# Criss-cross attention on 8 cores: unread identity transposes on TensorE at the start and where the stages change, and Wv loaded and split one group sooner

**Profiler page.** The page is one execution under the profiler, slowest core; times in us unless marked ns, Lnnn a source line. Parts: engine busy times, 40 slices in busy tenths (PEclk is TensorE's granted clock), DMA queues, the critical chain, the costliest instruction groups (busy, mean ns, idle before and its releaser), DMA issues.

```text
span 502.9 us, 11237 instructions; the slowest of 8 cores (499.6 to 502.9 us)
## 1 busy us (share of the span) xinstructions
PE 475.1 (94%) x3186; PEld 363.1 (72%) x3186; DVE 312.4 (62%) x622; ACT 222.6 (44%) x586; POOL 282.7 (56%) x295
## 2 busy tenths in 40 slices
PE   2999999999999999868999999999999999999997
PEld 1866666666666666526888888878888878888885
DVE  0355555555555555557677768676867686767773
ACT  1355656565655555544244424433443344334410
POOL 1236666666666666393665476547645764566470
PEclk9999999999999999978999999999999999999999
DMA  7999999999999998963286558655855585568222
GB/s 197 325 353 303 311 303 324 316 310 315 326 313 315 307 310 297 319 187 129 84 252 180 155 169 250 171 155 178 252 160 160 182 252 142 173 190 239 96 84 85
DMA packets 26769, 115.29 MB, mean 229 GB/s; under 512 B 3262, under 2 KB 3262, under 8 KB 16606
## 3 DMA queue, kind: packets, MB, share of 16 engines
q1 hardware_dynamic: 26710, 114.57, 73.3%
HBM read 80.94 MB, written 33.55 MB: 228 GB/s over the span
## 4 chain that ended last, share of the span: by engine, by line
PE 85%; ACT 7%; issue 5%; DMA 1%; DVE 1%; ACTq 0%; SPq 0%; DVEq 0%
PE ps_y L971 12%; PE ps_y L973 12%; PE ps_y L972 12%; PE ps_t L927 7%; PE ps_z L919 6%; PE ps_t L961 6%; PE ps_p L905 4%; PE ps_y L840 4%; PE ps_z L944 3%; PE ps_z L946 3%; PE ps_z L945 3%; ACT probs L524 3%; PE ps_y L859 3%; PE ps_y L858 3%; PE ps_y L860 3%
## 5 line engine op out<-in xcount | busy, mean ns | idle before, releaser
L451 POOL TENSOR_TENSOR x_lo<-tiles,x_hi 128x512 fp32r<-128x512 f32 x64 | 82.5, 1291 | 106.1 <-ACT x_hi L549 106.1
L971 PE MATMUL ps_y<-wv_hi,t_hi 128*128 128x512 f32 x256 | 105.9, 414 | 0.6 <-DVE t_lo L717 0.6
L559 ACT ACTIVATE t_hi<-ps_t 128x512 fp32r<-128x512 f32 x64 | 38.1, 595 | 147.9 <-PE ps_t L961 147.8
L973 PE MATMUL ps_y<-wv_hi,t_lo 128*128 128x512 f32 x256 | 100.5, 392 | 0.0
L972 PE MATMUL ps_y<-wv_lo,t_hi 128*128 128x512 f32 x256 | 99.8, 390 | 0.0
L445 POOL TENSOR_TENSOR t_lo<-tiles,t_hi 128x1024 fp32r<-128x1024 f32 x27 | 63.8, 2363 | 55.0 <-ACT t_hi L495 55.0
L457 POOL TENSOR_TENSOR xb<-tiles,gbv 128x512 f32<-128x512 f32 x64 | 82.5, 1290 | 1.2 <-DVE ost L747 1.2
L747 DVE SCALAR_TENSOR_TENSOR ost<-ps_y,scale,xb 128x512 f32<-128x512 f32 x64 | 48.0, 750 | 45.3 <-PE ps_y L973 43.8
L439 POOL COPY qk_own<-qk_row 64x128 f32<-64x128 f32 x128 | 52.1, 407 | 41.9 <-DVE qk_row L635 29.5
L712 DVE COPY row_lines<-ps_t 128x512 f32<-128x512 f32 x40 | 27.7, 692 | 68.5 <-PE ps_t L927 68.5
L919 PE MATMUL ps_z<-row_lines,joined 128*64 128x512 f32 x256 | 63.7, 619 | 0.0
(11 more groups left out here) (73 smaller groups left out, 819.9 us busy)
## 6 DMA issues: line engine op xcount, KB each, us to landing
tiles<-x_rows SPq DMA_DIRECT2D x31, 1024.0 KB, 9.9
row_sums<-ost SPq DMA_DIRECT2D x64, 256.0 KB, 7.1
tiles<-x_cols SPq DMA_DIRECT2D x16, 1024.0 KB, 9.4
tiles<-row_sums SPq DMA_DIRECT2D x15, 1024.0 KB, 7.9
out<-ost SPq DMA_DIRECT2D x15, 1024.0 KB, 6.1
row_lines<-x_lines SPq DMA_DIRECT2D x15, 512.0 KB, 11.0
row_lines<-x_lines SPq DMA_DIRECT2D x17, 256.0 KB, 10.4
tiles<-x_rows SPq DMA_DIRECT2D x4, 256.0 KB, 7.8
```

Of the source, the lines that this page charges most:

```text
L451: nc.gpsimd.tensor_tensor(x_lo[:, r, :], x_col(c, r), f32(x_hi[:, r, :]), ALU.subtract).then_inc(xcl_ok, 1)
L971: nc.tensor.matmul(bank, t_hi[:, r, l], wv_hi[:, ck, :], start=ck == 0, stop=False)
L973: last = nc.tensor.matmul(bank, t_lo[:, r, l], wv_hi[:, ck, :], start=False, stop=ck == CK - 1)
```

**Timings so far.**

| what | value |
|---|---|
| time, median of 3 | 507.31 us (505.1 to 507.5) |
| profiled execution, its own time | 504.45 us |
| its span on the slowest core (core 5) | 502.9 us (cores: 499.6 to 502.9) |
| PE busy | 475.1 us (94%) |
| DVE, POOL, ACT busy | 312.4, 282.7, 222.6 us |
| chain that ended last | PE 85%, ACT 7%, issue 5%, DMA 1%, DVE 1% |
| mean granted TensorE clock, by core | 0.986 to 0.993 |
| first matmul on x | at 9.08 us |

**Reference program.**

```python
q = jnp.einsum('oc,bchw->bohw', Wq, x) + bq[None, :, None, None]     # x: (4, 512, 128, 128), Wq: (64, 512)
k = jnp.einsum('oc,bchw->bohw', Wk, x) + bk[None, :, None, None]
v = jnp.einsum('oc,bchw->bohw', Wv, x) + bv[None, :, None, None]     # Wv: (512, 512)
energy_H = jnp.einsum('bchw,bciw->bhwi', q, k)
energy_H = jnp.where(diag, -jnp.inf, energy_H)
energy_W = jnp.einsum('bchw,bchj->bhwj', q, k)
attn = jax.nn.softmax(jnp.concatenate([energy_H, energy_W], axis=-1), axis=-1)
attn_H, attn_W = (attn[..., :h], attn[..., h:])
out = jnp.einsum('bciw,bhwi->bchw', v, attn_H)
out = out + jnp.einsum('bchj,bhwj->bchw', v, attn_W)
return gamma[0] * out + x
```

**Patch.** TensorE makes transposes of the identity into PSUM banks whose contents nobody reads: 34 before its first wait for the projection weights, then 10, 6 and 24 in the turns NR - 3, NR - 2 and NR - 1 of the row loop, 12 more in the last turn, and 6 after the first two column sums. The load of Wv is issued one turn sooner, ScalarE makes its high parts one turn sooner, and the high parts of the first column group's x are made one turn later than before.

```diff
-WV_AT = NR - 7
+WV_AT = NR - 8
 COLS_AT = NR - 6
-WV_SPLIT = NR - 4
+WV_SPLIT = NR - 5
 LATE = 2
 NATIVE = 5
+START_BUSY = 34
+END_BUSY = {NR - 3: 10, NR - 2: 6, NR - 1: 24}
...
-                if WV_SPLIT + 1 <= g < WV_SPLIT + 3:
-                    xc_high(group(NR), 2 * (g - WV_SPLIT - 1))
-                    xc_high(group(NR), 2 * (g - WV_SPLIT - 1) + 1)
+                if WV_SPLIT + 3 <= g < WV_SPLIT + 5:
+                    xc_high(group(NR), 2 * (g - WV_SPLIT - 3))
+                    xc_high(group(NR), 2 * (g - WV_SPLIT - 3) + 1)
...
+            def keep_busy(bank, count):
+                for _ in range(count):
+                    nc.tensor.transpose(bank[:, 0:P], ident[:, :], ident[:, :])
+
             pe.wait_ge(const_ok, 3)
+            keep_busy(ps_z[0], START_BUSY)
             pe.wait_ge(w_in, 16)
...
                 if project:
                     project_other(project)
+                keep_busy(ps_y[0], END_BUSY.get(g, 0))
                 if weigh and now:
                     transpose_exps(weigh)
...
                 if weigh and not now:
                     transpose_exps(weigh)
+                if g == NR - 1:
+                    keep_busy(ps_y[0], 12)
                 if energy:
                     energies(energy)
...
             column_sums(c0, 0)
             column_sums(c0, 1)
+            keep_busy(ps_y[0], 6)
 
             pe.wait_ge(stat_ok, 4)
             transpose_joined(c0, 0)
```

**Predicted.** TensorE was taken to bound both stages. 2.8 us net at the start plus 3.0 us net later (1.7 + 1.5 + 0.5 - 0.7) made 5.8 us, giving 501.6 us, range 498.5 to 505.8 us.

**After the run.** Run time went up by 0.65%.

| kernel, first chip | time |
|---|---|
| before | 506.56 us median of 8 |
| changed | 509.69 us median of 8 |
| ratio changed to before | 1.0065, 95% interval 1.0041 to 1.0089 |
| profiled execution of the changed kernel | 506.57 us, span 505.0 us (cores 501.0 to 505.0) |

The changed kernel is 0.65% slower there. On a second chip the same kernel measured 0.9976 of the kernel before (0.9960 to 0.9992). The profiled execution was the fastest of those on the first chip, 3.1 us under the median, so the profile accounts for only part of the median's loss. Some executions had cores of a die at a lower clock throughout; they are left out of all ratios, and where an experiment had too few others, the cores at full clock are read instead.

What follows compares the result with a forecast made beforehand.

Steps and rivals of the forecast that it cites:

- TensorE bounds both stages, so what is won reaches the end: Row and column stages: TensorE, busy 94% of the span, hardly waits, so time won at start or stage change reaches the end.
- the 5.3 that the sum gives them: Transposes without the split of Wv: 2.8 us at the start, 1.7 and 1.5 us later, less 0.7 us for unread work.
- "No DMA wait shows after the first tile": After the first tile: no DMA wait shows, so nearly all of the 5.8 us was expected in the time.
- 2.8 us net at the start: First tile: 34 transposes raise the clock before its projections; 3.7 us won, 0.9 us given back.
- The 0.9 us given back: Start: the 34 transposes end near 10 us, about 1 us after x has landed, costing 0.9 us.
- 1.7 + 0.5 us at the end of the row stage: Row sums of group 30 take 3.63 us against 1.94 for group 31: 1.7 us; split of Wv leaving the chain: 0.5.
- 1.5 us for the clock at the stage change: Between 225 and 230 us: granted clock 0.50 costs about 1.5 us over transposes, energies and first column sums.
- The strongest way to the other side: Clock stays low through the 34, first tile 2.4 us late; stage-change transposes hold up the chain without keeping the clock: 510 us.

**Why the prediction was wrong.**

The prediction was 501.6 us, 5.8 us won, with nearly all of it reaching the end. The changed kernel took 509.69 us on the chip where it was measured, 0.65% above the kernel before. **The main cause, as the profile of the slowest core shows it, is that row lines come late: those of group 27 (of 32) are now issued behind the load of Wv, land 18.9 us after their issue, and TensorE waits 2.7 us for them and then works 1.74 us longer at half clock, 4.5 us in all.** The second cause is on every chip: the high parts of x one turn later cost 2.5 us.

That the time went there is shown by that profile. That Wv ahead of them makes them later is shown too: the load took 3.2 to 5.2 us longer than the one before it on all eight cores, and on a second chip it had 4 to 8 us more to spare when issued ahead of Wv. That putting Wv back would have removed the wait on the first chip is argued: issued right behind the x tile, at about 175.4 us, and landing after 15.0 us like the load before it, the lines would have been there at 190.4 us, by estimate, some 4 us before TensorE came to them. It took slow queues as well: on the second chip, where no core of the profiled execution waited for row lines, the changed kernel measured 0.9976 instead of 1.0065.

- **TensorE bounds both stages, so what is won reaches the end.** Right for the transposes: alone they gave 501.04 us where the kernel before took 504.52, 3.5 us of the 5.3 that the sum gives them.
- **"No DMA wait shows after the first tile", so nearly all would be in the time.** This is the step that failed. It took the absence of waits for the absence of a limit, though the DMA engines were over 90% busy through most of the row stage, and it did not price the moved load at all. Row lines of group 27 had 7.9 us to spare on core 1 before. Behind Wv, which itself stands behind the last x tile of 1 MB, they had 1.1 us to spare on the second chip and were 2.7 us late on the first. With the lines issued ahead of Wv the margin was 8.3 us on core 0 of the second chip, where it was 3.0 us with the lines behind Wv. The Trainium skill, "DMA: Bandwidth & Descriptors", section on queues, rings and completion order, says that each DMA engine takes up a ring's descriptors in the order of the ring. By that rule the lines start after Wv, and the trace agrees: issued ahead of Wv they land after 10.7 us, behind it after 13.8 us on the same core.
- **2.8 us net at the start.** The mechanism was right on seven of eight cores, where the first tile's eight projections took 1.89 us. The size was off: on core 1 it was 1.66 us, since the last quarter of the first tile lands only at 11.20 us and TensorE now waits for it. The 0.9 us given back did not arise either, as on core 1 the transposes ended at 8.33 us and not near 10. On core 5, the slowest of the kernel before, nearly nothing was won (0.13 us): TensorE waited 1.54 us between the last transpose and x, the clock fell, and the projections took 3.20 us. Without the 34 transposes the kernel took 505.92 us instead of 503.58, 2.3 us more.
- **1.7 + 0.5 us at the end of the row stage, for the clock and for the split of Wv off the chain.** The clock's part was mis-sized: row sums of group 31 came 0.98 us sooner after those of group 28, with clock, split and added transposes together. The split's part did not come at all: it is made in two turns, and moved one turn its second half (1.14 us of ScalarE) stands ahead of the last keys where its first half had stood. With the split put back, the same stretch took 15.7 us on its chip, as in the changed kernel.
- **1.5 us for the clock at the stage change.** The clock does stay up from 225 to 230 us (1.00 on all cores). With the transposes alone the interval from the last row sums to the first product with Wv fell from 14.3 us to 13.1 us on most cores. But the prediction did not look at what the change does to x there. The high parts made one turn later let GpSimd's subtractions run beside VectorE's totals, which took 1.24, 1.15 and 0.84 us instead of 0.15, 0.16 and 0.23, and the interval was 15.5 us or more. With GpSimd's subtractions held back until after the totals, and nothing else changed, it was 13.1 us again.
- **The strongest way to the other side** was a clock that does not rise. It rose on every core, though on core 5 it fell again before the first tile was done; the loss came from the moved load and the moved high parts.

What stays open: why row lines come so late on the first chip. Its queues were already slower before Wv was loaded, on some cores: row lines issued between 156 and 170 us took 12.0 to 15.1 us to land on five cores, where on the second chip the changed kernel's took 9.4 to 12.1. The kernel with Wv put back was not run on that chip, and TensorE's earlier start may have its share in the wait. Open too is what held up the untraced executions there, of which the median is 3.1 us above the traced one.

**What to carry to other kernels.**

Before a load is moved, look at the loads behind it in the same queue and at how long each lands before it is used: a wait of zero can hide a margin of 8 us or of 1 us, and the next chip may take the difference. Unread work that keeps TensorE's clock up is worth what the cold stretches cost and no more; a single new wait of 2.7 us made a cold stretch of its own here. Work that is made in two turns does not leave a place by being moved one turn. When work of GpSimd is moved, look at what VectorE does beside it, small operations above all.

**What the runs showed of the hardware.**

- VectorE's product and sum of two 128x4 tiles took 1.24 and 1.15 us beside GpSimd's subtraction of 128x512, of which one takes 1.26 us, and 0.15 and 0.16 us without it. The reciprocal, in the same stretch, took 0.18 us in both. The long ones end as an operation of GpSimd ends. The Trainium skill, "SBUF — State Buffer", section "Who interferes with whom", says that a VectorE operation with two inputs in SBUF contends with a GpSimd operation that reads SBUF, and that the shared port pair is held as an exclusive lock. The trace agrees: the product and the sum have two inputs there, the reciprocal one. The scaling by gamma, with one such tile and a scalar, took 0.84 us instead of 0.23 and also ends as GpSimd's operation ends.
- TensorE's wait of 2.7 us at full clock was followed by about 3 us at 1.2 GHz (a granted clock of 0.69 from 197 to 199 us and 0.50 from 199 to 201), so that the wait cost 4.5 us. Waits of 1.4 and 1.7 us on two other cores, in the same turn, were not followed by a lower clock; at the start of core 5 a wait of 1.54 us with three short ones behind it was, at 0.55.
- The same kernel was 0.65% slower than its predecessor on one chip and 0.24% faster on another, each with an interval that excludes 1: on the one, the row lines behind Wv landed 12.8 to 18.9 us after issue, on the other 13.8 to 15.6 us.
